# Attention with per-head normalisation: the reciprocal's round trip moved from the sync engine's DMA queue to the scalar engine's, and the divide two steps earlier

## The chip, the cores and the metric

The kernel runs on one core of a Trainium2 chip. A core has a matrix engine (TensorE, PE in the profile), a vector engine (VectorE, DVE), a scalar engine (ScalarE, ACT), a general engine (GpSimd, POOL) and a sync engine (SyncE, SP), each with its own instruction stream. The streams meet only at semaphores: a `wait_ge` holds its own engine's stream until another engine, or a DMA that has landed, has raised the semaphore. In this kernel SP and ScalarE issue DMAs, each on a queue of its own. The metric is the device time of one execution in microseconds (us), median of several runs.

## What is computed

For 8 sequences of 512 rows and 512 channels: layer norm of x, cross attention with 16 heads of 32 channels over a context of 512 rows, a gated residual, a second layer norm and a gated feed-forward block whose inputs are mixed with the previous row.

```python
Q, K, V = proj(norm(x), q_w, q_b), proj(ctx, k_w, k_b), proj(ctx, v_w, v_b)   # 16 heads of 32
scores = Q @ K.T / sqrt(32);  scores = where(mask, -1e9, scores)
out = (softmax(scores) @ V) @ o_w.T + o_b
x = x + tanh(g_xattn) * out
n = norm(x);  xp = n shifted down by one row
r = sigmoid((mu_r * n + (1 - mu_r) * xp) @ W_r.T)
k = (mu_k * n + (1 - mu_k) * xp) @ W_k.T
x = x + tanh(g_ffn) * r * (square(relu(k)) @ W_v.T)
```

All arithmetic is in float32; matrix products outside the attention's own are made from three products of rounded high and low parts.

## The kernel before

Stage 1 is the attention. It runs over the 8 sequences ("batches", `b`), in each over 4 groups of heads (`c` = 0 to 3), and in each group over 16 tiles (`i`), four heads of four blocks of 128 query rows. A group is `g = 4 b + c`. Stage 2 (output projection, norm, feed-forward) runs after it over 16 units of 256 rows.

A tile goes through all engines. TensorE computes the scores (L564) three tiles ahead, VectorE adds the mask, negates and takes the minimum (L966), ScalarE takes the exponential two tiles ahead and sums it (L783), TensorE transposes the result (L571), and VectorE (even tiles, L972) or ScalarE (odd tiles, L790) copies it out of PSUM into `pT`. The scores of tile 13 of a group and later are already those of the next group. The PSUM bank of a transpose is used again two tiles later, so the copy of tile i has to be done when the transposes of tile i + 2 begin. Between them, spread over the steps by a table written by hand (`PE_SIDE`), TensorE computes parts of the projections K, V and Q of later groups (L537, L545); ScalarE and VectorE write their high and low parts (L733, L950), or VectorE adds the bias of V (L930). A Q or K item that ends in step 5 is written out by ScalarE in step 6 and by VectorE in step 7; so it is in c = 0 and c = 1, while in c = 2 and c = 3 it is a V item that ends there. VectorE also takes the statistics of rows for later batches (L914), in c = 3 at steps 7 and 9 and in c = 0 at steps 3 and 5.

At a group's end, after tile 15, VectorE computes the reciprocals of the 16 x 128 sums (`reciprocals`, L978). TensorE waits for them and transposes them (item R, L550), then multiplies `pT` with V for all four heads (`context`, L583). VectorE copies the transposed reciprocals to `rden_rows` (L937). They have to be spread over the partitions, which takes a round trip through DRAM: one DMA stores them (`store_rden`, L404, 8 KB), and after it has landed four DMAs, one for each head, read them back, each into 32 partitions (`spread_rden`, L412, 64 KB each, into `rden_bc`). The `divide` (L958) of group g then multiplies the context product with `rden_bc` into `ctx_sb`, in the step `DIVIDE_STEP` = 12 of group g + 1. The next product of `context` waits for it, at the end of group g + 1.

SP issues, in a fixed order within a group: the stores of Q and K parts (L369, L371), `store_rden`, the loads of the next group's Q and K bands (`load_bands`, L381, six DMAs of 256 KB), `spread_rden`, further stores, the store of the context (`store_context`, L400), and in c = 0 the load of the next batch's context (`load_ctx`). ScalarE already issues the DMAs that prepare the next batch's x (`prepare`, L740 to L759). In the last batch SP also loads the weights and the first inputs of stage 2, some of them behind waits; `store_rden` and `spread_rden` of the last groups stand behind those.

In the last group of stage 1, VectorE also computes the first residual and its norm for stage 2 (`residual1`, `normalise2`, L1076), and GpSimd splits the weights (L1256). For the last group of all, the item R comes in stage 2.

Of the kernel before, what the change touches and what calls it, by code (L numbers as in the profile page):

```python
# [26 lines left out]
B, S, D = 8, 512, 512  # L27
NH, HD = 16, 32
CH = D // P
TT = S // P  # L30
GH = P // HD
GROUPS = NH // GH
TILES = GH * TT
# [61 lines left out]
        (nb - 2, 3, 7), (nb - 2, 3, 9), (nb - 1, 0, 3), (nb - 1, 0, 5))  # L95


DIVIDE_STEP = 12
HI_SIDE, LO_SIDE = ([out_side(pe_side, lag) for pe_side in (PE_SIDE_FIRST, PE_SIDE)] for lag in (0, 1))

C_ITEMS, T_ITEMS = [("C", n) for n in range(CH)], [("T", n) for n in range(TT)]
# [27 lines left out]
def build(nc, x, ctxT, mask, g_xattn, g_ffn, wq, bq, wk, bk, wv, bv, wo, bo, wr, wkk, wvv, mur, muk, ident_d, xT_d, out,  # L129
# [11 lines left out]
    with keep:  # L141
# [36 lines left out]
        rden_bc = sb(stage1, "rden_bc", [P, S])  # L178
# [90 lines left out]
        def side_no(b, item):  # L269

            return number(b, item, "CTKQVR")
# [16 lines left out]
        def done(number):  # L288

            return number + 1 + SIDE_BANKS  # L290
# [5 lines left out]
        def is_last(b):  # L296
            return b == B - 1
# [18 lines left out]
        def _(sp):  # L316
# [47 lines left out]
            def store(b, kind, n):  # L364

                which = "QK".index(kind)
                g = n if b is None else b * GROUPS + n
                sp.wait_ge(side_hi, hi_no(b, (kind, n)) + 1)
                sp.dma_start(qk_dram[g, which, 0], qk_hi[which][:].bitcast(F32)).then_inc(part_st[which][0], 16)  # L369
                sp.wait_ge(side_done, done(side_no(b, (kind, n))))  # L370
                sp.dma_start(qk_dram[g, which, 1], qk_lo[which][:].bitcast(F32)).then_inc(part_st[which][1], 16)  # L371

            def load_bands(g, kind):

                which = "QK".index(kind)
                sp.wait_ge(s_mm, (g - 1) * TILES + HEAD)
                for part in range(2):
                    sp.wait_ge(part_st[which][part], g * 16)
                    for band in range(BANDS):
                        if ((0, 0, 1), (0, 1, 0))[which][band] == part:  # L380
                            sp.dma_start(stack[g % 2][which][HD * band:HD * (band + 1), :, :].bitcast(F32),  # L381
                                         qk_dram[g, which, part].rearrange("(j d) t -> d j t", j=GH)).then_inc(
                                             stacked[which], 16)
# [9 lines left out]
            def load_w2(n):  # L393
                if n >= 2:
                    sp.wait_ge(w2_lo_done[n - 2], 1)
                sp.dma_start(w2_raw[:, n % 2], W2[n].rearrange("(a p) e -> p a e", p=P)).then_inc(w2_ld[n % 2], 16)

            def store_context(b, c):
                sp.wait_ge(ctx_done, b * GROUPS + c + 1)
                sp.dma_start(ctx_dram[bass.ds(b * D + c * P, P), :], ctx_sb[:, c % 2, :]).then_inc(ctx_st[c % 2], 16)  # L400

            def store_rden(b, c):
                sp.wait_ge(side_done, done(side_no(b, ("R", c))))
                sp.dma_start(rden_dram[b * GROUPS + c].rearrange("(r q) -> r q", r=TILES),  # L404
                             rden_rows[c % 2]).then_inc(rden_st, 16)

            def spread_rden(g):

                sp.wait_ge(rden_st, (g + 1) * 16)
                sp.wait_ge(ctx_done, g)  # L410
                for j in range(GH):
                    sp.dma_start(rden_bc[j * HD:(j + 1) * HD, :],  # L412
                                 rden_dram[g:g + 1, j * S:(j + 1) * S].to_broadcast([HD, S])).then_inc(rden_ld, 16)

            def batch(b):
                more = not is_last(b)
                for c in range(GROUPS):
                    g = b * GROUPS + c
                    previous = (b, c - 1) if c else (b - 1, GROUPS - 1)
                    if c == 0:  # L420
                        store(*((b - 1, "Q", 5) if b else (None, "Q", 1)))
                    if c == 1:
                        store(b, "Q", 2)
                    if c == 2 and not more:
                        load_w2(0)
                    if c == 3 and more:
                        store(b, "K", 4)
                    if g:
                        store_rden(*previous)
                    if c == 0 and b == 0:  # L430
                        load_bands(1, "Q")
                        store(0, "K", 1)
                        load_bands(1, "K")
                    elif c < 3:
                        load_bands(g + 1, "K")
                        load_bands(g + 1, "Q")
                    elif more:
                        load_bands(g + 1, "Q")
                        load_bands(g + 1, "K")
                    if g:  # L440
                        spread_rden(g - 1)
                    if c == 0:
                        store(b, "K", 2)
                    if c == 1:
                        store(b, "Q", 3)
                    if g:
                        store_context(*previous)
                    if c == 0 and more:
                        load_ctx(b + 1)
                    if c == 1:  # L450
                        store(b, "K", 3)
                    if c == 2 and more:
                        store(b, "Q", 4)
                    if c == 3 and more:
                        store(b, "K", 5)
                    if c == 2 and not more:

                        load_unit(0, 0)
                        sp.wait_ge(side_mm, mm_no(b, ("V", 3)) + 1)
                        load_w2(1)  # L460
                        load_unit(0, 1)
                        load_w2(2)
                        load_w2(3)
# [4 lines left out]

            sp.wait_ge(ctx_st[0], 16 * 2 * B + DMA_HEAD)
            sp.wait_ge(ctx_st[1], 16 * (2 * B - 1) + DMA_HEAD)  # L470

            store_rden(B - 1, GROUPS - 1)
            spread_rden(B * GROUPS - 1)

            def step2(b, h):
                if not is_last(b):
# [226 lines left out]
        def _(act):  # L703
# [58 lines left out]
            def prepare(b, c, i):  # L762

                for nb in (b + 1, b + 2):
                    if nb < B and (b, c, i) in prepare_at(nb):
                        what, n = prepare_at(nb)[b, c, i]
                        if what == "rows":
                            load_rows(nb, n)
                        if what == "xT":
                            load_xT(nb, n)  # L770
                        if what == "store":
                            store_mean_rstd(nb)
                        if what == "spread":
                            spread_mean_rstd(nb)

            def exp(b, c, i):
                if i == TILES and b * GROUPS + c:
                    act.wait_ge(rden_ready, b * GROUPS + c + HEAD)
                act.wait_ge(s_min, tile_no(b, c, i) + 1 + S_BANKS)
                act.wait_ge(p_tr, tile_no(b, c, i) + 1)  # L780
                g = (c + i // TILES) % 2
                k = i % TILES
                nc.scalar.activation(probs[:, i % P_RING, :], neg_s[:, i % SM_RING, :], ACT.Exp,  # L783
                                     bias=negmax[:, k:k + 1], scale=-1.0,
                                     accum_out=den[:, g, k:k + 1]).then_inc(p_exp, 1)
# [31 lines left out]
            def batch(b):  # L817
                for c in range(GROUPS):
                    for i in range(TILES):
                        tile_step(b, c, i)  # L820
                        prepare(b, c, i)
                        if is_last(b) and (c, i) in SPLIT_W2:
                            split_w2(SPLIT_W2.index((c, i)))
                        if is_last(b) and (c, i) == FIRST_CONTEXT:
                            context_hi(0, 0)
                    for kind, n in listed(HI_SIDE, b, c, END):
                        side(b, kind, n)
                    if is_last(b) and (c, END) in SPLIT_W2:
                        split_w2(SPLIT_W2.index((c, END)))
                    if is_last(b) and c == GROUPS - 1:  # L830
                        context_hi(0, 1)
# [31 lines left out]
            def mixed_hi(b, h, n):  # L863
                act.wait_ge(mix_done[n], (b * 2 + h + 1) * CH)
                nc.scalar.copy(mix_hi[n][:], mix[n][:]).then_inc(mixhi_done[n], 1)
# [20 lines left out]
                    mixed_hi(nb, nh, 1)  # L886

            mixed_hi(0, 0, 0)
            mixed_hi(0, 0, 1)
            for b in range(B):  # L890
                step2(b, 0)
                step2(b, 1)
# [418 lines left out]
```

## Time and profile before

| | |
|---|---|
| Median of 3 runs | 1182.22 us (1181.86 to 1183.55) |
| The profiled execution | 1183.55 us, the slowest of the three |
| Its span, first to last instruction | 1181.1 us |
| TensorE busy | 1129.6 us, 96% |
| VectorE busy | 900.2 us, 76% |
| ScalarE busy | 694.0 us, 59% |
| GpSimd busy | 353.1 us, 30% |
| DMA, queue of SP | 43.3% of 16 engines' span |
| DMA, queue of ScalarE | 5.1% |
| Mean granted TensorE clock | 0.992 |

The shares are means over two stages. The span runs from the first to the last instruction; the time of the execution is 2.4 us longer. An issue of a DMA is done by an engine's sequencer and isn't counted as busy time of the engine; in a timeline it is marked by a q behind the engine's name.

### The profile page before, as it was taken

What the parts mean: (1) busy time and instruction counts of PE and PEld (TensorE: products, weight loads), DVE (VectorE), ACT (ScalarE), POOL (GpSimd) and SP (SyncE); (2) the same over time, 40 slices, a digit from 0 to 9 for tenths busy, and PEclk for the clock granted to TensorE, in tenths of its full rate; (3) what the DMA queues carried; (4) which work ended last, traced back from release to release, by engine and by line L of the source; (5) the groups of instructions that cost most, each with busy time, mean ns of one, the idle gap of its engine ahead of it and who ended that gap; (6) DMA issues with size and microseconds to landing.
All of it is one profiled execution on the core that took longest, in us unless ns stands there. A gap on an engine that the chain in (4) does not pass through costs nothing. (4 is left out here: it accounts for less than half of the span.)

```text
span 1181.1 us, 21541 instructions
## 1 busy us (share of the span) xinstructions
PE 1129.6 (96%) x7216; PEld 898.9 (76%) x7216; DVE 900.2 (76%) x1955; ACT 694.0 (59%) x1531; POOL 353.1 (30%) x574
## 2 busy tenths in 40 slices
PE   3899999999999999999999999869999999999997
PEld 2777777778678778777777777557888888888886
DVE  5686887788788878887887788778677766776664
ACT  4576777677777767776777677763223322332231
POOL 2135035045026016115215300053343234323421
PEclk9999999999999999999999999989999999999999
DMA  7665764774675567567657554731131122112200
GB/s 258 164 191 154 185 196 133 197 206 119 196 202 150 162 208 185 134 181 212 155 161 213 147 142 122 206 112 55 61 101 54 54 67 95 54 54 70 91 19 36
DMA packets 95644, 162.47 MB, mean 138 GB/s; under 512 B 13232, under 2 KB 22576, under 8 KB 95408
## 3 DMA queue, kind: packets, MB, share of 16 engines
q1 hardware_dynamic: 85136, 143.77, 43.3%
q10 hardware_dynamic: 10400, 17.33, 5.1%
q8 instruction: 59, 0.97, 0.4%
q14 instruction: 49, 0.40, 0.1%
HBM read 109.91 MB, written 49.57 MB: 135 GB/s over the span
## 5 line engine op out<-in xcount | busy, mean ns | idle before, releaser
L783 ACT ACTIVATE probs<-neg_s,negmax 128x512 f32<-128x512 f32 x512 | 367.9, 720 | 62.5 <-DVE negmax L966 60.2
L966 DVE CUSTOM_DVE_ANT_0 neg_s<-bank,mask_big 128x512 f32<-128x512 f32 x512 | 345.5, 682 | 12.9 <-PE bank L564 4.9
L571 PE MATMUL bank<-ident,probs 128*128 128x128 f32 x2048 | 308.8, 274 | 5.2 <-DVE pT L972 4.9
L571 PEld LDWEIGHTS bank<-ident,probs 128*128 128x128 f32 x2048 | 248.4, 141 | 53.9 <-issue 6.4
L972 DVE COPY pT<-bank 128x512 f32<-128x512 f32 x256 | 176.2, 688 | 116.5 <-PE bank L571 115.5
L564 PE MATMUL bank<-k_stack,q_stack 96*128 96x512 f32 x512 | 242.1, 473 | 3.4 <-DMA q_stack<-q_lo 2.6
L790 ACT COPY pT<-bank 128x512 f32<-128x512 f32 x256 | 148.4, 580 | 134.8 <-PE bank L571 134.4
L583 PE MATMUL bank<-pT,v_sb 128*32 128x512 f32 x1024 | 117.9, 601 | 0.0
L872 ACT ACTIVATE relu<-bank 128x512 f32<-128x512 f32 x32 | 19.2, 598 | 149.0 <-PE bank L501 149.0
L564 PEld LDWEIGHTS bank<-k_stack,q_stack 96*128 96x128 f32 x512 | 97.3, 190 | 5.0 <-DMA q_stack<-q_lo 2.8
L783 ACT ACTIVATION_READ_ACCUMULATOR probs<-neg_s,negmax 128x1 f32 x512 | 96.8, 189 | 0.0
L1252 POOL TENSOR_TENSOR o_sb<-o_sb,x 128x1024 f32<-128x1024 f32 x16 | 39.1, 2442 | 173.4 <-DVE o_sb L1135 173.4
L1182 POOL COPY mean_rstd<-mv 128x4 f32<-128x4 f32 x7 | 1.3, 186 | 284.5 <-DVE mv L922 246.8
L583 PEld LDWEIGHTS bank<-pT,v_sb 128*32 128x32 f32 x1024 | 30.6, 110 | 63.4 <-issue 59.5
L1188 POOL TENSOR_TENSOR x_rows<-x_rows 128x512 f32<-128x512 f32 x28 | 35.8, 1287 | 122.3 <-DMA x_rows<-mr_dram 80.1
L1237 POOL TENSOR_TENSOR x_in<-x_in,tgbo 128x1024 f32<-128x1024 f32 x16 | 39.5, 2466 | 102.4 <-DMA x_in<-x 101.5
L537 PE MATMUL bank<-cT_lo,wk_hi 128*128 128x512 f32 x128 | 52.9, 413 | 16.9 <-DVE cT_lo L941 16.9
L537 PE MATMUL bank<-xT_lo,wq_hi 128*128 128x512 f32 x128 | 53.3, 417 | 2.1 <-DVE xT_lo L945 2.1
L1120 DVE TENSOR_TENSOR kact_lo<-kact,kact_hi 128x1024 fp32r<-128x1024 f32 x16 | 40.7, 2541 | 17.9 <-ACT kact_hi L874 17.9
L1060 DVE SCALAR_TENSOR_TENSOR x<-bank,tg,x_in 128x512 f32<-128x512 f32 x32 | 23.9, 750 | 37.1 <-POOL o_sb L1252 35.8
L537 PE MATMUL bank<-cT_hi,wk_hi 128*128 128x512 f32 x128 | 51.4, 401 | 0.0
L537 PE MATMUL bank<-cT_hi,wk_lo 128*128 128x512 f32 x128 | 51.4, 401 | 0.0
(119 smaller groups left out, 2131.4 us busy)
## 6 DMA issues: line engine op xcount, KB each, us to landing
q_stack<-qk_dram SPq DMA_DIRECT2D x93, 256.0 KB, 6.2
k_stack<-qk_dram SPq DMA_DIRECT2D x93, 256.0 KB, 5.1
cT_raw<-ctxT SPq DMA_DIRECT2D x8, 1024.0 KB, 7.8
rden_bc<-rden_dram SPq DMA_DIRECT2D x128, 64.0 KB, 6.2
ctx_dram<-ctx_sb SPq DMA_DIRECT2D x32, 256.0 KB, 2.1
c_raw<-ctx_dram SPq DMA_DIRECT2D x16, 512.0 KB, 4.7
x_in<-x SPq DMA_DIRECT2D x16, 512.0 KB, 5.7
out<-o_sb SPq DMA_DIRECT2D x16, 512.0 KB, 3.3
```

Source lines behind the costliest of these rows:

```text
L537: mm = nc.tensor.matmul(bank[:], left[:, at // TERMS, cols], right[:, at // TERMS, :], start=(at == 0), stop=(at == TERMS * CH - 1))
L564: nc.tensor.matmul(s_bank[tile_no(b, c, i) % S_BANKS][:], stack[slot][0][:, j, q * P:(q + 1) * P], stack[slot][1][:, j, :], start=True, st ...
L571: mm = nc.tensor.transpose(pt_bank[i % 2][:, a * P:(a + 1) * P], probs[:, i % P_RING, a * P:(a + 1) * P], ident[:])
L583: mm = nc.tensor.matmul(pv_bank[j * HD:(j + 1) * HD, :], v_sb[:, a, head * HD:(head + 1) * HD], pT[:, j, a, :], start=(a == 0), stop=(a == ...
L783: nc.scalar.activation(probs[:, i % P_RING, :], neg_s[:, i % SM_RING, :], ACT.Exp, bias=negmax[:, k:k + 1], scale=-1.0, accum_out=den[:, g ...
L790: nc.scalar.copy(pT[:, j, :, q * P:(q + 1) * P], blocks(pt_bank[i % 2])).then_inc(pt_out[1], 1)
L966: nc.vector.tensor_tensor_reduce(neg_s[:, i % SM_RING, :], s_bank[tile_no(b, c, i) % S_BANKS][:], mask_big[:, q, :], 1.0, 3e38, ALU.add, A ...
L972: nc.vector.tensor_copy(pT[:, j, :, q * P:(q + 1) * P], blocks(pt_bank[i % 2])).then_inc(pt_out[0], 1)
L1120: nc.vector.tensor_tensor(kact_lo[:].rearrange("p a t -> p (a t)"), kact[:].rearrange("p m d -> p (m d)"), kact_hi[:].rearrange("p a t -> ...
L1188: nc.gpsimd.tensor_tensor(x_rows[:, 2 + a % 2, :], x_rows[:, 2 + a % 2, :], x_rows[:, 0, :], ALU.subtract).then_inc(x_mid, 1)
L1237: nc.gpsimd.tensor_tensor(x_in[:, h], x_in[:, h], tgbo[:, None, :].to_broadcast([P, UM, D]), ALU.add).then_inc(xb_done, 1)
L1252: nc.gpsimd.tensor_tensor(o_sb[:, h], o_sb[:, h], x1[:, h], ALU.add).then_inc(o_done, 1)
```

## The change

The store and the spreads of the reciprocals are issued by ScalarE instead of SP: the store in tile 1 of the next group, two spreads in tile 5 and two in tile 7 (in stage 2: the store behind the first `mixed_hi`, the four spreads behind the second). The divide comes in step 10 instead of 12. On SP the remaining DMAs are put in a new order: the context's store stands behind all stores of Q and K parts of its group, and the load of the next context behind it.

```diff
-DIVIDE_STEP = 12
+DIVIDE_STEP = 10
+RDEN_STORE, RDEN_SPREAD = 1, (5, 7)
...
@@ block.sync @@
-            def store_rden(b, c):
-                sp.wait_ge(side_done, done(side_no(b, ("R", c))))
-                sp.dma_start(rden_dram[b * GROUPS + c].rearrange("(r q) -> r q", r=TILES),
-                             rden_rows[c % 2]).then_inc(rden_st, 16)
-
-            def spread_rden(g):
-
-                sp.wait_ge(rden_st, (g + 1) * 16)
-                sp.wait_ge(ctx_done, g)
-                for j in range(GH):
-                    sp.dma_start(rden_bc[j * HD:(j + 1) * HD, :],
-                                 rden_dram[g:g + 1, j * S:(j + 1) * S].to_broadcast([HD, S])).then_inc(rden_ld, 16)
...
                     if c == 0:
                         store(*((b - 1, "Q", 5) if b else (None, "Q", 1)))
+                        if b:
+                            load_bands(g + 1, "K")
+                        load_bands(g + 1, "Q")
+                        if b == 0:
+                            store(0, "K", 1)
+                            load_bands(1, "K")
+                        store(b, "K", 2)
                     if c == 1:
                         store(b, "Q", 2)
-                    if c == 2 and not more:
-                        load_w2(0)
+                        load_bands(g + 1, "K")
+                        load_bands(g + 1, "Q")
+                        store(b, "Q", 3)
+                        store(b, "K", 3)
+                    if c == 2:
+                        if not more:
+                            load_w2(0)
+                        load_bands(g + 1, "K")
+                        load_bands(g + 1, "Q")
+                        if more:
+                            store(b, "Q", 4)
                     if c == 3 and more:
                         store(b, "K", 4)
-                    if g:
-                        store_rden(*previous)
...
                         load_bands(g + 1, "Q")
                         load_bands(g + 1, "K")
+                        store(b, "K", 5)
                     if g:
-                        spread_rden(g - 1)
...
-                    if g:
-                        store_context(*previous)
+                        store_context(*((b, c - 1) if c else (b - 1, GROUPS - 1)))
                     if c == 0 and more:
                         load_ctx(b + 1)
...
-            store_rden(B - 1, GROUPS - 1)
-            spread_rden(B * GROUPS - 1)
...
@@ block.scalar @@
+            def store_rden(b, c):
+                act.wait_ge(side_done, done(side_no(b, ("R", c))))
+                act.dma_start(rden_dram[b * GROUPS + c].rearrange("(r q) -> r q", r=TILES),
+                              rden_rows[c % 2]).then_inc(rden_st, 16)
+
+            def spread_rden(g, heads):
+
+                act.wait_ge(rden_st, (g + 1) * 16)
+                act.wait_ge(ctx_done, g)
+                for j in heads:
+                    act.dma_start(rden_bc[j * HD:(j + 1) * HD, :],
+                                  rden_dram[g:g + 1, j * S:(j + 1) * S].to_broadcast([HD, S])).then_inc(rden_ld, 16)
...
                     for i in range(TILES):
                         tile_step(b, c, i)
                         prepare(b, c, i)
+                        if b + c and i == RDEN_STORE:
+                            store_rden(*((b, c - 1) if c else (b - 1, GROUPS - 1)))
+                        if b + c and i in RDEN_SPREAD:
+                            heads = RDEN_SPREAD.index(i)
+                            spread_rden(b * GROUPS + c - 1, range(2 * heads, 2 * heads + 2))
...
             mixed_hi(0, 0, 0)
+            store_rden(B - 1, GROUPS - 1)
             mixed_hi(0, 0, 1)
+            spread_rden(B * GROUPS - 1, range(GH))
```

## Rows read from the trace of the kernel before

**Rows 1.** Windows, groups 13 to 16 (c = 1, 2, 3, 0), transpose to transpose: length, busy, clock.

```profile
343.79:367.06 23.27, 23.17 (x162) 17.84 (x162) 18.60 (x47) 18.09 (x44) 12.68 (x12) 1.00 0.83 247
367.06:390.41 23.35, 23.20 (x162) 17.91 (x162) 18.13 (x46) 16.76 (x42) 11.97 (x13) 1.00 0.46 114
390.41:413.91 23.50, 23.19 (x161) 17.90 (x162) 19.22 (x48) 17.26 (x43) 0.00 (x0) 1.00 0.67 178
413.91:436.99 23.08, 23.08 (x162) 17.90 (x162) 19.22 (x52) 17.07 (x42) 3.16 (x16) 1.00 0.61 168
```

**Rows 2.** Timeline, TensorE, ends of c = 0, 1, 3: start, length, instruction, idle before.

```profile
343.51 0.40 PE L564 MATMUL bank<-k_stack,q_stack 96*128 96x512 f32 x1
343.79 0.27 PE L550 MATMUL bank<-ident,rden 128*16 128x128 f32 x1
...
366.56 0.40 PE L564 MATMUL bank<-k_stack,q_stack 96*128 96x512 f32 x1
367.06 0.27 PE L550 MATMUL bank<-ident,rden 128*16 128x128 f32 x1
...
413.91 0.27 PE L550 MATMUL bank<-ident,rden 128*16 128x128 f32 x1 [0.31 <-DVE rden L978]
```

**Rows 3.** Timeline, VectorE, steps 10 to 15 of c = 1; last row c = 2.

```profile
360.10 0.69 DVE L972 COPY pT<-bank 128x512 f32<-128x512 f32 x1 [0.15 <-PE bank L571]
...
362.38 0.69 DVE L972 COPY pT<-bank 128x512 f32<-128x512 f32 x1 [0.21 <-PE bank L571]
...
366.67 0.25 DVE L978 RECIPROCAL rden<-den 128x16 f32<-128x16 f32 x1
...
385.72 0.69 DVE L972 COPY pT<-bank 128x512 f32<-128x512 f32 x1 [0.20 <-PE bank L571]
```

**Rows 4.** Timeline, c = 0: VectorE's step 12, TensorE's transposes of step 14.

```profile
339.77 0.68 DVE L972 COPY pT<-bank 128x512 f32<-128x512 f32 x1
...
341.24 0.60 PE L571 MATMUL bank<-ident,probs 128*128 128x128 f32 x4
```

**Rows 5.** Timeline, SP's queue, the four spreads of the same group.

```profile
325.68 1.77 SPq L412 DMA_DIRECT2D rden_bc<-rden_dram  x4
```

**Rows 6.** Line 412, the spreads, from issue to landing.

```profile
DMA to landing us min/median/max: 1.9/6.2/7.8
```

**Rows 7.** Timeline, ScalarE, a DMA between two operations in c = 3.

```profile
396.54 0.59 ACT L790 COPY pT<-bank 128x512 f32<-128x512 f32 x1 [3.28 <-PE bank L571]
396.74 0.33 ACTq L740 DMA_DIRECT2D x_rows<-x  x1
397.02 0.72 ACT L783 ACTIVATE probs<-neg_s,negmax 128x512 f32<-128x512 f32 x1
```

**Rows 8.** Timeline, ScalarE and TensorE, steps 5 to 9 of c = 1.

```profile
354.44 0.59 ACT L790 COPY pT<-bank 128x512 f32<-128x512 f32 x1 [0.27 <-PE bank L571]
354.92 0.73 ACT L783 ACTIVATE probs<-neg_s,negmax 128x512 f32<-128x512 f32 x1
...
356.91 0.58 ACT L790 COPY pT<-bank 128x512 f32<-128x512 f32 x1
...
358.33 0.60 PE L571 MATMUL bank<-ident,probs 128*128 128x128 f32 x4
359.46 0.60 PE L571 MATMUL bank<-ident,probs 128*128 128x128 f32 x4
```

**Rows 9.** Line 404, the store of the reciprocals, from issue to landing.

```profile
DMA to landing us min/median/max: 1.3/3.0/5.9
```

**Rows 10.** Line 740, loads of `x_rows` issued by ScalarE, from issue to landing.

```profile
DMA to landing us min/median/max: 2.9/3.3/8.2
```

**Rows 11.** Timeline, end of the last group: the divide, GpSimd's split, the normalisation.

```profile
788.60 0.69 DVE L958 TENSOR_TENSOR ctx_sb<-bank,rden_bc 128x512 f32<-128x512 f32 x1 [0.40 <-DMA rden_bc<-rden_dram]
...
789.36 4.51 POOL L1256 TENSOR_TENSOR w2r_lo<-w_raw,w2r_hi 128x2048 fp32r<-128x2048 f32 x1
...
790.24 6.42 DVE L1076 TENSOR_SCALAR xh<-x,mv,rstd 128x512 f32<-128x512 f32 x2
```

More of the change, by code:

```diff
@@ L418, in batch @@
                     g = b * GROUPS + c
-                    previous = (b, c - 1) if c else (b - 1, GROUPS - 1)
                     if c == 0:
                         store(*((b - 1, "Q", 5) if b else (None, "Q", 1)))
+                        if b:
[5 more added lines that the diff above has]
+                        store(b, "K", 2)
@@ L426, in batch @@
                     if c == 3 and more:
                         store(b, "K", 4)
-                    if g:
-                        store_rden(*previous)
[L430 to L437, printed above, removed]
                         load_bands(g + 1, "Q")
@@ L439, in batch @@
                         load_bands(g + 1, "K")
+                        store(b, "K", 5)
                     if g:
-                        spread_rden(g - 1)
[L442 to L445, printed above, removed]
-                    if g:
-                        store_context(*previous)
+                        store_context(*((b, c - 1) if c else (b - 1, GROUPS - 1)))
                     if c == 0 and more:
@@ L449, in batch @@
                         load_ctx(b + 1)
[L450 to L455, printed above, removed]
                     if c == 2 and not more:
```

## The prediction

> **What bounds the kernel now.** I read the page first: TensorE is busy for 96% of the span (the table above), so another engine matters only where TensorE waits for it. The list of waits then names one wait of TensorE that the change can reach: the transpose of the reciprocals (line 550) for VectorE's reciprocal (line 978). So I cut one batch into its four groups, transpose to transpose. They last 23.08 us (c = 0), 23.27 (c = 1), 23.35 (c = 2) and 23.50 (c = 3), with the clock at full speed in all four and the same amount of TensorE work in each [rows 1]; the other batches repeat this to 0.1 us. The reader is to see 0.19, 0.27 and 0.42 us over the shortest group.
>
> The timeline of TensorE at a group's end says where this goes. In c = 0 the transpose starts 0.28 us after the start of the last scores matmul: that is TensorE's own pace. In c = 1 it starts 0.50 us after, and in c = 3 it is marked as waiting for `rden` [rows 2]. VectorE computes the reciprocal last in the group, so what made VectorE late is the question.
>
> VectorE's timeline in c = 1 [rows 3]: it waits 0.15 us for TensorE before the copy of step 10 and 0.21 us before the copy of step 12; then the divide follows, and from there to the reciprocal (366.67) it has no idle bracket. In c = 2 the copy of step 12 has the same wait (0.20). In c = 0 and c = 3 the last such bracket lies before step 10, because the statistics and the V output fill the steps before.
>
> **The change, part by part.** (a) *The divide at step 10 instead of 12.* The number of VectorE instructions stays. What can be won is idle time between the two places. In c = 1, start to start, VectorE needs 0.61 us for a copy, 0.61 for a masked minimum and 0.60 for a divide. With the divide right after the copy at 360.10 the sequence is divide 360.71, two minima 361.31 and 361.92, copy of step 12 at 362.52 instead of 362.38, next minimum at 363.13 instead of 362.38 + 0.61 + 0.60 = 363.59: 0.46 us ahead. The reciprocal then starts near 366.2, and the transpose is held by TensorE alone, at 366.56 + 0.28 = 366.84 instead of 367.06: 0.2 us. In c = 2 the same slack is there and 0.27 us is to be had. In c = 0 there is nothing to gain, since TensorE is not held, and in c = 3 nothing although 0.42 us is lost there: without idle between steps 10 and 12 the reciprocal ends where it did. Over the kernel: 8 groups with c = 1 by 0.19 and 7 with c = 2 by 0.27 (the last batch's is different, below) is 1.5 + 1.9 = 3.4 us gained. What the earlier divide pushes back in c = 0 and c = 3 is two minima and the copy of step 12, by 0.60. In c = 0 that copy, now 339.77 to 340.45, would end at 341.05, and the transposes that reuse its bank start at 341.24 [rows 4]: covered, with 0.19 to spare, so 0. Without that cover the whole 0.60 in 8 groups would be 4.8 us, the upper bound.
>
> (b) *The store and the four spreads leave SP's queue.* In the group that begins at 320.7 SP has issued the spreads by 327.45 [rows 5], and with even the slowest landing of any, 7.8 us [rows 6], they are there at 335.3, before the divide, which follows the copy of 339.77 [rows 4]: they were hidden. What is queued behind them on SP, the band loads, is needed only at step 13 of the group. So SP's relief is worth nothing: 0. The context store now stands behind the stores of K or Q, but the slot it frees is needed a whole group later: 0.
>
> (c) *Five issues per group enter ScalarE's stream*, 160 in all. One is free: with `x_rows` issued between a copy and an exponential the distance from start to start is 0.48 us (396.54 to 397.02) [rows 7], the same as without one (354.44 to 354.92) [rows 8]. So the store at step 1 costs nothing. Two in a row are not: SP's four take 1.77, 0.44 each [rows 5], so the second of each pair delays ScalarE by about 0.44. I walk this through c = 1, the worst together with c = 0, since a Q or K output sits in step 6. After the pair of step 5 the copy of step 7 moves from 356.91 to 357.35 and ends at 357.93; TensorE needs it at 358.33 [rows 8]. After the pair of step 7 the delay is 0.9 in all, exponential 10 starts near 357.35 + 0.92 = 358.27 and ends at 358.99, needed one step of 1.13 later, at 359.46; the idle that ScalarE has ahead of its copies (0.27 at 354.44) pays the rest back. Cost 0, with only 0.4 us left. Bounds: below 0, as nothing here can speed ScalarE; above, if a pair costs a full 0.9, 0.5 us in each of 15 groups, 7 us.
>
> (d) *The wait for the store, now on ScalarE.* ScalarE can issue the store behind the copy of step 1, 6.3 us into the group (396.74 less 390.41 [rows 1, 7]), and reaches the first spread behind the copy of step 5, at 10.65 + 0.2 (354.44 less 343.79 [rows 1, 8]). Everything behind it (exponentials, copies out of PSUM) waits along, and TensorE's transposes wait for them. So the store must land within 4.6 us, or 5.0 with the 0.4 of slack. On SP it landed in 1.3 / 3.0 / 5.9 us (least, median, most) [rows 9]. On ScalarE's queue a 256 KB load took 2.9 / 3.3 / 8.2 [rows 10], the long ones being those issued at this very place in c = 3, among SP's band loads. I take 4, nearer the store's own median than the load's 8.2, since it moves 8 KB and the loads ahead of it now start 0.5 us sooner. Cost 0; at the store's worst 5.9 it is 0.9 in c = 0 and 1.
>
> The Trainium skill (DMA: Bandwidth & Descriptors, Issuing engines are not separate DMA queues) says that DMAs from SP and ScalarE run on the same 16 engines and interleave, so that another issuer saves only the time of issuing. The 8.2 us above agree, and by that rule (b) and (d) together can only be zero or a loss; with 8.2 for the store it would be the slower rival below.
>
> (e) *The spreads as a new wait of the divide.* The second pair goes out behind the copy of step 7, at about 357.55 and 358.0, and the divide comes at 360.71 (c = 1). Spreads landed in 1.9 us at best and 6.2 in the median, when queued behind band loads [rows 6]; here the bands are nearly through, so I take 2.5 and cost it at 0, with about 0.2 us to spare in c = 1.
>
> (f) *The last batch.* Group c = 2 there has less TensorE work and runs at the pace of VectorE and ScalarE; the pairs delay ScalarE before its split of W_o, which VectorE and then TensorE wait for: a loss of 0.3, once (from 0 to the two pairs' 0.88, taken low because ScalarE has some idle there). The 0.40 us wait of the divide at 788.60 goes, but gains nothing: the normalisation that TensorE waits for runs beside GpSimd's `w2r_lo`, from 789.36 for 4.51 us, and its two instructions take 6.42 us there [rows 11]. Earlier VectorE meets the same neighbour. The final store and spreads lie under the first k projection: 0.
>
> Sum: 3.4 - 0.3 = 3.1 us gained. The profiled execution took 1183.55 us with 1181.1 of span, the slowest of three, so by itself it would become 1180.4; it lies 1.3 above the median of 1182.22, and against that the forecast is 1179.1. TensorE idles in the last group and its clock falls to the lower level there; a shift can move where, which I allow 1 us either way in the range. A measurement of this kernel can tell 0.2%, 2.4 us, from no change.
>
> **Rivals.** *Nothing measurable.* Slack and cost cancel: the pairs and late spreads take back 0.1 to 0.2 us in the 23 groups where cover is thin. For it speaks the 0.4 us margin in (c) and 0.2 in (e); against it that c = 2 has no Q or K output in step 6, so its 1.9 us stand. It gives 1180 to 1183, say 1181.3. *Slower: the store holds ScalarE.* Place: ScalarE's wait ahead of the first spread. It decides from a landing of 5.0 us on; each 0.1 beyond costs 0.1 in the 15 groups c = 0 and c = 1, and from 5.6 also in c = 2. At 5.4 the sum is -3.1 + 15 x 0.4 = +2.9, 1185; at 5.9, -3.1 + 15 x 0.9 + 7 x 0.3 = +12.5, 1194.7. For it speaks that the store is issued in the middle of SP's 1.5 MB of band loads; against it that it is one small row for each DMA engine, and its median of 3.0. *More than forecast:* c = 3 loses its wait too, 7 x 0.4 = 2.9 more, 1176. Against it: no idle time of VectorE lies between the two places. *The change does not do what it says:* the spreads are late on ScalarE so that the divide at step 10 waits until where it stood; then VectorE's gain goes and the time is 1182 to 1184. I count it half with the first rival, half with the slower one.
>
> **How the numbers follow.** Forecast 0.45, more than forecast 0.05, nothing measurable 0.27, slower 0.23. The forecast lies 0.7 us beyond the bound of 0.2% (1179.9), so a little of its chance falls to "same": faster 0.47, same 0.30, slower 0.23. The likeliest case alone is 1177.5 to 1180.5. The range goes from near the case of more gain (1176.2; I take 1176.8) up into the slower rival, to a landing near 5.6 us: 1188.
>
> **What would show it.** Windows over a middle batch: c = 1 and c = 2 at 23.1, c = 0 still 23.1, c = 3 still 23.5. On VectorE no wait for `rden_bc` at the divide. On ScalarE an exponential about 0.4 us later after each pair, and the first spread issued directly behind the copy of step 5. The store's landing under 5 us. Wrong would be: groups with c = 0 above 23.3, exponential 8 late by over 0.8, or TensorE's transposes waiting for ScalarE in steps 8 to 11.

## The result, and the profile after

The changed kernel takes 1204.74 us (median of 4 runs, 1202.29 to 1205.76); the kernel before took 1182.88 in the same rounds. The ratio is 1.0182, with a 95% interval of 1.0162 to 1.0202: 1.8% slower, where 0.26% faster was forecast. The profiled execution took 1200.83 us, a little less than any of the four, with 1198.6 of span. The execution profiled before (1183.55) was among its slow ones, so between the two traces only 17.5 us of the 21.9 us between the medians can be seen.

The same four groups of the fourth batch (c = 1, 2, 3, 0), transpose to transpose, by the view of windows: stretch, length, busy time of each engine, clock, DMA.

```profile
352.34:376.40 24.06, 23.44 (x162) 17.65 (x161) 18.31 (x47) 17.77 (x44) 11.95 (x11) 1.00 0.71 201
376.40:399.43 23.03, 23.03 (x162) 17.89 (x161) 18.21 (x46) 16.64 (x41) 12.66 (x14) 1.00 0.45 114
399.43:423.93 24.50, 23.36 (x162) 17.73 (x161) 19.31 (x48) 17.19 (x42) 0.00 (x0) 1.00 0.64 164
423.93:449.39 25.46, 23.45 (x162) 17.93 (x161) 19.33 (x52) 17.47 (x42) 3.19 (x16) 1.00 0.71 193
```

Against [rows 1], c = 2 went from 23.35 to 23.03, as forecast. The three others grew: c = 1 by 0.79, c = 3 by 1.00, c = 0 by 2.38. With such windows over all groups the 17.5 us come apart: c = 0 +10.0 (7 groups), c = 3 +5.7 (7), c = 1 +4.8 (8), c = 2 -1.6 (7), the last two groups +0.9 and -1.4, and -0.9 ahead of the first group. That -0.9 is not the change's: all seven experiments below are 0.5 to 1.6 us shorter there than the trace of the kernel before.

TensorE's list of waits has new entries, and the wait that was to go is small. Columns: engine and line, who ended the wait, us in total, times, longest; first the change, then before.

```profile
PE bank L550 <- ACT probs L775: 13.1, 12, 1.6
...
PE bank L550 <- ACT pT L782: 7.3, 16, 0.5
...
PE bank L529 <- DVE rden L977: 0.8, 1, 0.8
```

```profile
PE bank L550 <- DVE rden L978: 3.8, 11, 1.4
```

Only part of this is the earlier divide's doing: with the divide alone (first experiment) 2.7 us of the wait are left, 0.3 in each of six groups of c = 3 and 0.9 once in the last batch.

So TensorE's transposes (now line 550) wait for ScalarE's exponential. What ScalarE does is seen in the timeline of group 16 (c = 0, from 423.93), the rows of SP's queue and of ScalarE; the second fence is TensorE in the same group:

```profile
425.89 2.47 SPq L382 DMA_DIRECT2D k_stack<-qk_dram  x3
428.59 1.26 SPq L382 DMA_DIRECT2D q_stack<-qk_dram  x3
...
430.05 0.33 ACTq L757 DMA_DIRECT2D rden_dram<-ctx_sb  x1
...
434.58 0.59 ACT L782 COPY pT<-bank 128x512 f32<-128x512 f32 x1
437.30 0.81 ACTq L765 DMA_DIRECT2D rden_bc<-rden_dram  x2
438.20 0.72 ACT L775 ACTIVATE probs<-neg_s,negmax 128x512 f32<-128x512 f32 x1 [3.04 <-DVE negmax L965]
438.56 0.31 ACTq L765 DMA_DIRECT2D rden_bc<-rden_dram  x1
...
440.20 0.57 ACT L782 COPY pT<-bank 128x512 f32<-128x512 f32 x1
```

```profile
439.07 0.66 PE L550 MATMUL bank<-ident,probs 128*128 128x128 f32 x4 [1.54 <-ACT probs L775]
```

The copy of step 5 ends at 435.17, and then ScalarE computes nothing for 3.04 us. The bracket names VectorE's `negmax`, but that was done long before. What ended the wait is a DMA: the spreads go out at 437.30 and the exponential (of tile 8, "exponential 8" below) follows them. The store had left at 430.05. Its landing, and that of the last band load that SP issued before it (429.42), by the view of each line for this one DMA, load first:

```profile
DMA to landing us min/median/max: 7.7/7.7/7.7
```

```profile
DMA to landing us min/median/max: 7.2/7.2/7.2
```

429.42 + 7.7 and 430.05 + 7.2 are 437.1 and 437.3 (the views round to 0.1): the store of 8 KB lands right behind the 256 KB load, and at 437.30 ScalarE goes on. Over all stores the view of line 757 gives the same picture beside the 1.3/3.0/5.9 of [rows 9]:

```profile
DMA to landing us min/median/max: 1.3/5.7/7.2
```

In c = 2, where the bands can be loaded earlier (SP issued them at 375.29 to 378.00 in group 14, the store left at 382.54), it landed after 2.4 us, and there ScalarE was not held. The spreads (line 765) did better than costed, 2.0 in the median:

```profile
DMA to landing us min/median/max: 1.9/2.0/3.4
```

### The profile page after: what moved, and what is told of

Read it like the earlier page. It is cut to its first block, busy times and chain, and to the rows that moved or that the text cites. A ratio compares the mean times of both kernels' runs of the same rounds, so it can differ in the third digit from the quotient of the medians.

```text
span 1198.6 us, 21572 instructions
## 1 busy us (share of the span) xinstructions
PE 1130.4 (94%) x7216; PEld 893.5 (75%) x7216; DVE 899.2 (75%) x1955; ACT 692.2 (58%) x1531; POOL 355.1 (30%) x574
## 4 chain that ended last, share of the span: by engine, by line
PE 72%; DMA 11%; issue 5%; ACT 4%; DVE 3%; ACTq 2%; POOL 1%; SPq 1%; POOLq 0%; DVEq 0%
PE bank L480 25%; PE bank L550 14%; PE bank L516 11%; DMA rden_dram<-ctx_sb 10%; PE bank L562 9%; PE bank L543 6%; PE bank L524 5%; ACTq L765 2%; PE bank L617 1%; ACT probs L775 1%; DVE xh L1075 1%; DMA pT<-wkT 1%; ACT pT L782 1%; ACT kact_hi L871 1%; DMA x_rows<-xT_d 1%
## 5 line engine op out<-in xcount | busy, mean ns | idle before, releaser
L550 PEld LDWEIGHTS bank<-ident,probs 128*128 128x128 f32 x2048 | 244.8, 141 | 84.4 <-ACT probs L775 35.6
L516 PE MATMUL bank<-xT_hi,wq_hi 128*128 128x512 f32 x128 | 51.0, 399 | 0.0
```

Of the source, the lines that this page charges most:

```text
L516: mm = nc.tensor.matmul(bank[:], left[:, at // TERMS, cols], right[:, at // TERMS, :], start=(at == 0), stop=(at == TERMS * CH - 1))
L550: mm = nc.tensor.transpose(pt_bank[i % 2][:, a * P:(a + 1) * P], probs[:, i % P_RING, a * P:(a + 1) * P], ident[:])
```

## The experiments

**The divide alone.** `DIVIDE_STEP = 10` in the kernel before, nothing else.

```diff
-DIVIDE_STEP = 12
+DIVIDE_STEP = 10
```

> The kernel before with DIVIDE_STEP = 10 and nothing else; the DMAs stay on SP. My theory: the loss of the full change is all in the queue's part, and the divide's part is worth what part (a) said: groups c = 1 and c = 2 go from 23.28 and 23.34 us to about 23.05, c = 0 and c = 3 stay at 23.08 and 23.5, so 3.4 us less than before, ratio 0.997. Rival (the early divide pushes VectorE's copies and minima past TensorE's need, and is part of the loss): c = 0 and c = 3 longer than before, ratio 1.000 or more.

Measured: 1177.22 us, ratio 0.9954 (0.9940 to 0.9968). Windows, c = 1, 2, 3, 0:

```profile
341.10:364.11 23.01, 23.01 (x163) 17.87 (x162) 18.31 (x47) 17.95 (x44) 11.04 (x10) 1.00 0.69 207
364.11:387.15 23.04, 23.04 (x162) 17.90 (x161) 18.21 (x46) 16.66 (x41) 13.58 (x15) 1.00 0.48 115
387.15:410.71 23.56, 23.26 (x162) 17.80 (x161) 19.22 (x48) 17.41 (x43) 0.00 (x0) 1.00 0.70 181
410.71:433.79 23.08, 23.08 (x161) 17.86 (x162) 19.22 (x52) 17.13 (x42) 3.15 (x16) 1.00 0.75 200
```

TensorE has no idle time left in c = 1 and c = 2, c = 0 is as before and c = 3 keeps its loss. Over the kernel c = 1 gives 1.5 us and c = 2 gives 2.1: 3.6, where 3.4 was costed. Three of the eight groups of c = 1 stay at 23.16 to 23.24, the others are at 23.0. The measured 0.46% is 5.4 us, more than the ratio of 0.997 that was expected; where the rest may come from is below, with the clock.

**The queue alone.** The changed kernel with the divide back at step 12.

```diff
-DIVIDE_STEP = 10
+DIVIDE_STEP = 12
```

> The changed kernel with DIVIDE_STEP back at 12: only the DMAs are moved. Store theory (ScalarE is held until the store of the reciprocals has landed, and the store lands only behind SP's band loads): as slow as the full change or up to 3 us slower, since c = 2 loses its gain: ratio to before 1.018 to 1.022. Rival (the early divide or late spreads make the loss): back at 1.000.

Measured: 1202.95 us, ratio 1.0170 (1.0154 to 1.0186). The loss is in the moved DMAs. It came out a little below the 1.018 to 1.022 expected. In the full change the divide had gained only the 1.6 us of c = 2, or 0.14%, and the two intervals can't show so little; in this trace c = 2 is back at 23.35. Groups of one kind differ from trace to trace: c = 1 loses 10.0 us here and 4.8 in the change, c = 0 7.4 and 10.0, c = 3 3.4 and 5.7. Of the 10.0, an estimated 1.7 us are the clock's. In group 17, behind two waits of TensorE for ScalarE (1.22 and 0.47 us), the granted clock was at its lower level, half of the upper, for 3.4 us:

```profile
464.97:468.38 3.41, 3.41 (x13) 2.83 (x12) 2.35 (x7) 2.92 (x9) 0.00 (x0) 0.50 0.53 161
```

**The store one tile earlier.** Five issues and all waits stay on ScalarE.

```diff
-RDEN_STORE, RDEN_SPREAD = 1, (5, 7)
+RDEN_STORE, RDEN_SPREAD = 0, (5, 7)
```

> The changed kernel with the store issued in tile 0 instead of tile 1 (RDEN_STORE = 0), all else the same, so the same five issues on ScalarE, the same waits. Store theory: it is issued near +2 us, ahead of most of SP's band loads, lands by +7, ScalarE isn't held at tile 5; c = 1 and c = 2 at 23.05, c = 0 at 23.1, c = 3 at 23.5; ratio 0.997. Rival A (the pairs of issues themselves hold ScalarE): c = 0 and c = 1 stay above 23.4, ratio over 1.003. Rival B (a small DMA from ScalarE is slow whenever bands are in flight): landing still at +11 to +13 and the ratio 1.018.

Measured: 1179.15 us, ratio 0.9978 (0.9966 to 0.9989). Windows of c = 3 and c = 0:

```profile
386.86:410.35 23.49, 23.20 (x162) 17.76 (x161) 19.23 (x48) 17.41 (x43) 0.00 (x0) 1.00 0.65 170
410.35:433.43 23.08, 23.08 (x162) 17.85 (x162) 19.22 (x52) 17.23 (x42) 3.17 (x16) 1.00 0.75 211
```

The store's landing, view of line 757:

```profile
DMA to landing us min/median/max: 1.3/3.7/6.9
```

One tile, and 2% of the time. Both rivals fall: the pairs of issues do not hold TensorE, and a small DMA from ScalarE is not slow as such. The new order of SP's other DMAs is in this kernel too, so it isn't what costs. The 6.9 at most is from c = 2, where the bands are already ahead in tile 0; it is issued at +0.9 there (us from the group's start) and is back long before tile 5.

**The spreads two tiles later.** The store lands as late as in the change, but ScalarE asks for it later.

```diff
-DIVIDE_STEP = 10
-RDEN_STORE, RDEN_SPREAD = 1, (5, 7)
+DIVIDE_STEP = 12
+RDEN_STORE, RDEN_SPREAD = 1, (7, 9)
```

> The changed kernel with the spreads in tiles 7 and 9 instead of 5 and 7 and the divide at step 12; the store stays in tile 1 and lands as late as before. Store theory: ScalarE reaches the first spread at about +13.1, when the store has landed in all but a few groups (+11.2 to +13.4), so at most 0.3 us is lost in c = 0; the second pair lands near +17.6, before the divide at +19.2; ratio 0.999 to 1.003. Rival (the issues, not the wait): the loss stays, since there are as many issues: ratio over 1.01.

Measured: 1181.62 us, ratio 0.9992 (0.9982 to 1.0001). Its stores still took 5.6 us in the median:

```profile
DMA to landing us min/median/max: 1.3/5.6/6.8
```

and c = 0, the worst group of the change, is at its old length:

```profile
413.08:436.16 23.08, 23.08 (x161) 17.91 (x162) 19.22 (x52) 17.26 (x42) 3.15 (x16) 1.00 0.65 173
```

A slow landing alone costs nothing; what costs is that ScalarE waits for it. This trace also shows that the loads need not all be issued before the store. In groups 5, 9, 13, 21 and 25 (c = 1) only three or four of the six were; SP issued the rest up to 2 us behind it, and the store took 5.1 to 5.8 us all the same.

**Fewer loads ahead of the store.** The changed kernel; on SP one wait between the first three and the last three band loads of each group (shown for one kind of group).

```diff
+            def store_landed(g):
+                sp.wait_ge(rden_st, g * 16)
...
                         load_bands(g + 1, "K")
+                        store_landed(g)
                         load_bands(g + 1, "Q")
```

> The changed kernel, with one wait added on SP: between the first three and the last three band loads of a group it waits until the store of the reciprocals has landed. Store, spreads, divide stay where the change put them. In the traces so far the store lands 0.2 us behind the last band load issued before it. Order theory (the store is served behind whatever SP has issued before it, though it is on another queue): with three loads ahead it lands by +9 instead of +11 to +13, ScalarE isn't held, c = 1 and c = 2 at 23.05, ratio 0.996. Rival (the store needs 5 to 7 us on ScalarE's queue by itself): SP starts the second half at +12, the bands of the next group come late as well, ratio above 1.018.

Measured: 1179.27 us, ratio 0.9973 (0.9962 to 0.9984). The stores land after 2.3 us in the median (5.7 in the change), from the same place in ScalarE's stream:

```profile
DMA to landing us min/median/max: 1.3/2.3/5.2
```

```profile
341.74:364.76 23.02, 23.02 (x162) 17.87 (x162) 18.38 (x47) 17.84 (x44) 11.14 (x10) 1.00 0.71 210
364.76:387.79 23.03, 23.03 (x163) 17.90 (x161) 18.20 (x46) 16.62 (x41) 13.50 (x15) 1.00 0.41 115
```

So it was SP's loads around the store that made it late, and holding half of them back until it has landed cures it, although they then land later themselves. The ratio is a little above the 0.996 expected: c = 0 lost 1.9 us in all, in two groups above all. In group 28 the last of the four spreads landed 5.0 us after its issue, VectorE's divide waited for it, and the group took 24.29; in group 20 it was 4.4 us, 0.5 of waiting and 23.66. Why these spreads were late isn't shown.

```profile
707.77 0.69 DVE L964 TENSOR_TENSOR ctx_sb<-bank,rden_bc 128x512 f32<-128x512 f32 x1 [1.36 <-DMA rden_bc<-rden_dram]
```

**Holding ScalarE without moving a DMA.** The kernel of the first experiment; at tile 5 ScalarE waits for the next group's band loads.

```diff
+                        if b + c and i == 5 and b * GROUPS + c + 1 < B * GROUPS:
+                            for bands in stacked:
+                                act.wait_ge(bands, (b * GROUPS + c + 1) * BANDS * 16)
```

> The kernel of e1 (all DMAs on SP, divide at 10), with a wait put on ScalarE at tile 5: until the next group's band loads have landed. No DMA is moved, so this measures the price of holding ScalarE alone. The bands land at about +11.2 in c = 0, +13 to +14 in c = 1, +8 to +11 in c = 2, +13 in c = 3. Hold theory: each us beyond +11.2 costs a us of TensorE in c = 1 (2 to 3 each, 14 to 20 in all), c = 3 loses about 1 each, c = 0 and c = 2 nothing: 17 to 27 us over e1, ratio 1.010 to 1.019. Rival (ScalarE's lead of two tiles covers a hold, and the loss came from the moved DMAs): as e1, 0.9955.

Measured: 1188.27 us, ratio 1.0050 (1.0038 to 1.0062); 11 us over the first experiment, less than the 17 to 27 expected, because the bands landed earlier than I had taken from the kernel before (+11.1 to +13.6 in c = 1 and not +13 to +14.1): against the first experiment c = 1 lost 5.8 us in all. c = 0, for which no loss was expected, lost 3.4. ScalarE in group 13, and the windows of groups 13 and 16:

```profile
358.13 0.72 ACT L783 ACTIVATE probs<-neg_s,negmax 128x512 f32<-128x512 f32 x1 [1.96 <-DMA q_stack<-qk_dram]
```

```profile
344.93:369.34 24.41, 23.44 (x163) 17.70 (x162) 18.31 (x47) 17.77 (x44) 10.46 (x10) 1.00 0.70 199
...
416.20:440.06 23.86, 23.38 (x163) 17.98 (x161) 19.33 (x52) 17.47 (x42) 3.19 (x16) 1.00 0.72 201
```

This prices the hold. Over the groups of c = 0 and c = 1, exponential 8 starting at +11.75 or +11.90 leaves the group at 23.08; at +12.13 it is 23.33, at +12.66 23.86, at +13.11 24.32, at +13.59 24.79: free up to +11.9, then one for one. The same line holds in the changed kernel: in group 16 exponential 8 starts at 438.20 - 423.93 = +14.27, 2.4 past +11.9, and the group is 25.46 - 23.08 = 2.4 longer. In c = 3 the line begins near +12.9 (+12.74 gives 23.48, +13.24 gives 23.83), 1 us later. VectorE's lateness covers about half of that: in group 27, the one c = 3 without it (23.02 with the divide alone), the line begins near +12.4 (+12.51 gives 23.09, in the changed kernel +12.78 gives 23.37). Where the other half comes from wasn't looked into.

**Work taken out of c = 3.** The first experiment, and one row statistic moved ahead.

```diff
-        (nb - 2, 3, 7), (nb - 2, 3, 9), (nb - 1, 0, 3), (nb - 1, 0, 5))
+        (nb - 2, 3, 1), (nb - 2, 3, 9), (nb - 1, 0, 3), (nb - 1, 0, 5))
```

> The kernel before with DIVIDE_STEP = 10 (as e1) and one more edit: the first of the two row statistics of c = 3 in step 1 instead of step 7. My reading of c = 3: it kept its 0.45 us because VectorE had no idle time between steps 10 and 12, only before step 6. If so, work taken out from between and put where VectorE still idles shortens c = 3 from 23.5 to about 23.1, 3 us in all below e1: ratio 0.993. Rival (something else than VectorE's backlog sets the transpose in c = 3): no change from e1, 0.9955.

Measured: 1176.38 us, ratio 0.9945 (0.9930 to 0.9960), the fastest version here. Group 15 (c = 3):

```profile
386.66:409.70 23.04, 23.04 (x163) 17.83 (x161) 19.09 (x48) 17.50 (x42) 0.00 (x0) 1.00 0.71 185
```

c = 3 went from 23.56 to 23.04 here and to 23.02 to 23.10 in all, 2.8 us together (group 27 had been at 23.02 already). So what held c = 3 was work of VectorE behind its last idle time; moved ahead of that, it no longer counts. By the time of the whole kernel it can't be told from the first experiment (0.993 was expected, 3 us below it); the last group took 1.6 us more in this trace, which is the clock again.

**The clock in the last group.** The last group (c = 3 of the last batch) is 36.1 to 36.4 us long in the traces of before, of the early store, the late spreads, the split bands, the early statistics and the held ScalarE, and 34.65 to 34.77 in those of the change, the divide alone and the queue alone. In all of them TensorE stands idle for 2 us ahead of the first output projection, but only in the long ones is the clock down for the stretch after it. Windows of 7 us from 8 us into the group, before and then the change:

```profile
769.42:776.42 7.00, 6.52 (x28) 5.39 (x29) 4.20 (x11) 4.66 (x9) 1.38 (x1) 0.76 0.43 156
```

```profile
788.42:795.42 7.00, 6.38 (x36) 5.42 (x37) 5.03 (x13) 5.56 (x10) 2.28 (x1) 1.00 0.27 101
```

The granted clock is the third number from the right: 0.76 in the mean of this stretch before, that is, at its lower level (1.2 GHz) for part of it, and 1.00 (2.4 GHz) in the change. The long last groups are some 1.5 us longer than the short ones. That is the 1.6 us between the traces of the first experiment and of the early statistics, and may be most of the 1.8 us by which the first experiment gained more than its 3.6. Since all nine traces have the idle time and six the lower clock, the idle time alone doesn't decide it; what does was not settled.

## Why the prediction was wrong

**The step that failed is (d), the wait for the store on ScalarE.** The prediction took 4 us for the landing and costed the wait at 0. The stores landed after 5.1 to 6.5 us in c = 1 (median 5.6), 5.5 to 7.2 in c = 0 (6.0), 5.3 to 7.0 in c = 3 (6.7), and 2.3 to 3.8 in six of the eight groups of c = 2 (5.0 and 6.0 in the other two). The budget beside it was right: 4.6 to 5.0 us were allowed, and the measured line (exponential 8 free up to +11.9, and in most groups it starts 0.93 after the landing; the store leaves at +6.1) gives 4.8. So the error is the size of one term, and what hangs on it in c = 3, below.

How it came to be mis-sized is plain from [rows 9] and [rows 10]. The 1.3/3.0/5.9 was measured where SP issued the store, ahead of its own band loads. Even at that place the median hides the kinds of groups: the store took 4.1 to 5.5 us in seven of the eight groups of c = 1, and 1.8 to 3.4 in those of c = 0. The change issues it behind the loads. The 8.2 us of the `x_rows` load was measured at the new place, and was set aside because that load is 32 times larger. It was no outlier: all six such loads issued 6.33 us into a group of c = 3 took 7.6 to 8.2 us. The size was the wrong thing to go by: the 8 KB took 7.2 us at that place, and 2.3 us in the median from the same place in ScalarE's stream once three of the six loads were held back. The early store, the late spreads, the split bands and the held ScalarE each cut one link: landing late without being waited for costs nothing, waiting without any moved DMA costs one for one, and both together are the loss.

The "slower" rival named this mechanism, its place, its threshold (5.0, measured 4.8) and its price of 0.1 us for 0.1 us. It had too short a landing, 5.9 at the worst, and no price for c = 3: there the line only begins at +12.9, but landings of 6.7 pass that too, and its 7 groups cost 5.7 us. The 2.1 us it put on c = 2 did not come, as the store landed early there. The three groups that ScalarE holds lose 10.0 + 4.8 + 5.7 = 20.5 us; the rest of the windows gives 3.0 back, 17.5 in all, and of the 3.0 only the 1.6 of c = 2 are the change's gain.

**(a) The divide at step 10** held: 3.4 us costed, 3.6 measured when made alone, c = 2 at 23.04 and c = 1 at 23.0 in five of eight groups. In c = 3 no gain was costed because VectorE has no idle between the steps, and six of its seven groups gave none; moving one statistic from step 7 to step 1, ahead of VectorE's last idle time, gave the gain at once, which supports the reason. Group 27 is the exception: 23.34 before (0.16 below the others, where the prediction says that the batches repeat to 0.1), and 23.02 with the divide alone. In the change itself only c = 2 kept its gain.

**(b) SP's relief** stayed at 0 in itself. But with the store off SP's queue all six band loads are issued ahead of it, and the prediction counted that only as SP's relief and a start 0.5 us sooner.

**(c) The five issues** held. In c = 2 of the changed kernel exponential 8 starts at +11.68 where it was +11.21: 0.47 for the pair, 0.44 costed. With store and spreads in place and the landing early (third and fifth experiment), c = 1 and c = 2 are at 23.0, but for one group at 23.16: TensorE doesn't see them. Now and then a pair takes longer, though. In group 12 of the change it took 1.23 us instead of 0.81, exponential 8 began 0.4 us later for it, and the group lost as much.

**(e) The spreads as the divide's wait** held: they landed in 2.0 us in the median, 2.5 was taken, and VectorE never waited for them in the change. The rival in which they hold the divide is real all the same: it cost 1.9 us of waiting in the fifth experiment, in two groups. **(f) The last batch**: group 30 lost 0.9 us instead of 0.3, but only with ScalarE held (its store landed at +12.18); with the divide alone, and with the pairs in place and an early landing, it lost nothing (21.64 to 21.65). So the 0.3 costed for the pairs was 0. The clock in the last group moved by 1.5 us, where 1 was allowed.

The rule quoted behind (d) from the Trainium skill (DMA: Bandwidth & Descriptors, Issuing engines are not separate DMA queues) has two halves, and the traces treat them differently. That DMAs of two issuers share the same 16 engines, so that another issuer saves only issue time, agrees: the second queue brought nothing. That they interleave would let 8 KB slip in between 256 KB loads; here it landed at 437.3, 0.2 us after the last load issued before it, and 7.2 us after its own issue. The measurement decides: in this kernel the store got in between the loads only at their end (the figures are in the last section).

## What to carry to other kernels

Take a DMA's latency from where it will stand in the order of issues over all queues, with the bytes issued before it and just behind it on the other queues, and not from its size or its old place, nor from a median over places that differ; a row of another DMA at the new place is better evidence than a row of the same DMA at the old one. Put the wait for a DMA on an engine that has nothing urgent behind it, or so late that the worst landing is covered: one tile of distance was 2% of this kernel. And moving an instruction earlier on an engine pays only where that engine has idle time between the two places.

## What the runs showed of the hardware

**A small DMA on one queue lands behind the large ones of another.** In the changed kernel the store of 8 KB on ScalarE's queue landed 0.16 to 0.24 us after the last 256 KB load that SP had issued before it in 24 of 30 groups, 0.3 to 0.8 after it in four and up to 0.2 before it in two. In group 16 that was 7.2 us after issue with six loads ahead; with three of them held back it was 2.3 us in the median. The trace's records of single packets show where the time went. In group 16 the 16 packets of 512 bytes that make up the store ran 4.7 to 6.0 us after its issue. From that issue on, about 930 KB of packets of SP's queue ran ahead of the store's first, about 106 KB between them and none behind its last; the landing came 1.2 us after the last. In group 14, with little ahead, the first packet ran 0.85 us after the issue. So the store waited for its turn at the DMA engines. It isn't a strict order of issue: in the late-spreads trace, loads issued up to 2 us behind the store were served beside it. What sets the turns isn't shown.

**ScalarE's sequencer issues DMAs ahead of instructions that its engine still has to do.** In group 16 above, the third spread stands behind the copy of step 7 in ScalarE's program, but it was issued at 438.56 and the copy ran at 440.20. A DMA's place in ScalarE's stream therefore doesn't tell that what stands before it has run. The stores and spreads here have semaphores of their own for what they read and overwrite.

**In a pair of issues the second has the price.** One issue of 0.33 us between two operations of ScalarE costs nothing (0.48 us from start to start with and without it), the second of a pair 0.44 to 0.47 us as a rule; single issues of up to 1.6 us occur (5 of the 128 spreads took over 0.6).
